# The head of a gated attention and expert layer, with the first decays ahead of the second gates and 22 unread products on TensorE

**Trace summary.** The page is one execution under the profiler, slowest core; times in us unless marked ns, Lnnn a source line. Parts: engine busy times, 40 slices in busy tenths (PEclk is TensorE's granted clock), DMA queues, the critical chain, the costliest instruction groups (busy, mean ns, idle before and its releaser), DMA issues. The chain is left out here.

```text
span 153.9 us, 4090 instructions
## 1 busy us (share of the span) xinstructions
PE 130.5 (85%) x1379; PEld 95.3 (62%) x1379; DVE 132.2 (86%) x511; ACT 82.2 (53%) x159; POOL 63.4 (41%) x129
## 2 busy tenths in 40 slices
PE   0384593579999998799999999978999999999991
PEld 0263483435775665355687767756777878778770
DVE  4699999679598889999989999999999997796773
ACT  3269198468044116727899805795873244744320
POOL 8319326198988568975923122426200000000000
PEclk9999567559999879999999999999999999999999
DMA  4999366021111002000000000000200020002002
GB/s 145 286 271 229 71 169 159 12 44 33 19 38 42 9 18 51 8 8 0 0 4 6 0 0 4 0 0 0 75 0 0 2 72 0 2 0 72 0 0 68
DMA packets 13284, 7.38 MB, mean 48 GB/s; under 512 B 1696, under 2 KB 12976, under 8 KB 13264
## 3 DMA queue, kind: packets, MB, share of 16 engines
q1 hardware_dynamic: 12816, 6.83, 18.2%
q10 hardware_dynamic: 448, 0.30, 0.6%
HBM read 4.83 MB, written 1.05 MB: 38 GB/s over the span
## 5 line engine op out<-in xcount | busy, mean ns | idle before, releaser
L1500 DVE SCALAR_TENSOR_TENSOR xs<-bank,comb,xs 128x128 f32<-128x128 f32 x128 | 35.9, 342 | 5.5 <-PE bank L1015 5.4
L1015 PEld LDWEIGHTS bank<-w,hh 128*128 128x128 f32 x280 | 35.5, 191 | 6.4 <-issue 1.6
L1015 PE MATMUL bank<-w,hh 128*128 128x128 f32 x280 | 37.3, 278 | 0.6 <-DVE xs L1500 0.4
L996 PE MATMUL bank<-xnT,w 128*128 128x512 f16 x120 | 31.5, 379 | 0.9 <-DVE hh L1481 0.9
L653 ACT ACTIVATE hh<-bank 128x512 f32<-128x512 f32 x36 | 21.0, 594 | 19.6 <-PE bank L996 19.4
L960 PEld LDWEIGHTS bank<-vx,ct 64*64 64x64 f32 x512 | 16.2, 134 | 4.3 <-issue 2.7
L960 PE MATMUL bank<-vx,ct 64*64 64x17 f32 x512 | 17.8, 208 | 0.2 <-DVE ct L1336 0.2
L996 PEld LDWEIGHTS bank<-xnT,w 128*128 128x128 f16 x120 | 11.3, 98 | 8.2 <-issue 1.7
L409 POOL TENSOR_TENSOR kw<-vx,tok 128x128 f32<-128x128 f32 x32 | 12.6, 425 | 5.8 <-DVE tok L1326 3.4
L916 PE MATMUL bank<-qblk,kT 128*64 128x512 f16 x96 | 14.2, 410 | 0.6 <-issue 0.4
L1336 DVE SCALAR_TENSOR_TENSOR ct<-bank,dd 128x512 f32<-128x512 f32 x16 | 10.9, 685 | 2.0 <-PE bank L916 1.6
(11 more groups left out here) (135 smaller groups left out, 232.6 us busy)
## 6 DMA issues: line engine op xcount, KB each, us to landing
xs<-in_x SPq DMA_DIRECT2D x4, 256.0 KB, 5.7
cx<-in_ctx SPq DMA_DIRECT2D x4, 256.0 KB, 6.0
qblk<-qT SPq DMA_DIRECT2D x32, 32.0 KB, 2.0
w<-in_w SPq DMA_DIRECT2D x2, 512.0 KB, 4.5
mr<-in_mr SPq DMA_DIRECT2D x2, 384.0 KB, 7.1
out<-xs SPq DMA_DIRECT2D x3, 256.0 KB, 2.3
gl<-in_gl SPq DMA_DIRECT2D x1, 384.0 KB, 5.3
mr<-pm SPq DMA_DIRECT2D x12, 8.0 KB, 1.9
```

The costliest lines, as they stand in the source:

```text
L996: ins = pe.matmul(pH[e % 2][:, :], w12[:, u, e], xnT2[:, f % 2, v], start=(i == 0), stop=(i == 2))
L1015: ins = pe.matmul(pO[n % 2][:, t * P:(t + 1) * P], hh[:, e, t * P:(t + 1) * P], w2[:, e], start=True, stop=True)
L1500: ins = V.scalar_tensor_tensor(ob[:, a], src[:, t * P:(t + 1) * P], comb[:, f % 2, t, e:e + 1], (ob if e else x2)[:, a], ALU.mult, ALU.add)
```

**Old kernel.**

- median of three runs: 155.16 us (155.11 to 156.23)
- the profiled execution's own time: 155.67 us
- its span: 153.9 us
- TensorE busy (matmul): 130.5 us, 85%
- VectorE busy: 132.2 us, 86%
- ScalarE busy: 82.2 us, 53%
- GpSimd busy: 63.4 us, 41%

**Reference program.**

```python
xn = layernorm(x)                                   # x, ctx: (8, 256, 128)
# per batch and head (8 heads of 16), q = xn, k = v = ctx
i = gate_in @ Wi.T + bi;  f = gate_in @ Wf.T + bf   # gate_in = concat(q, k, v)
csum = cumsum(log_sigmoid(f))
Dt   = where(tril, csum[i] - csum[j], -inf) + i[j]
m    = max_j(Dt);  D = exp(Dt - m)
Ct   = (q @ k.T) * D / 4
h    = (Ct @ v) / (max(|sum(Ct)|, exp(-m)) + 1e-6)
x    = x + layernorm_per_head(h) * gn_w + gn_b
# on layernorm(x): top 2 of 8 experts (silu, 128 wide) and a shared gated expert
x    = x + sum_e(comb_e * silu(xf @ w1_e) @ w2_e) + sigmoid(xf @ wg) * shared(xf)
```

**Patch.** The order of calls in the head is changed on every queue, three waits and one bank follow from it, one of the memsets of `qblk` is done by ScalarE as a copy with scale 0, and TensorE gets `keep_busy`: in four places a run of products of 512 columns into a bank, 22 in all, whose results are overwritten unread. `shift(3)` is added on GpSimd since ScalarE instead of VectorE now normalises group 3. Behind the head nothing changes.

```diff
--- before.py
+++ after.py
@@ -165,7 +165,7 @@
             return pH[t] if b < EARLY else pD[t]
 
         def scores_bank(b, t):
-            return pO[0] if b < EARLY and t else pS
+            return pO[1] if b < EARLY and t else pS
 
         QBANK = (pH[0], pO[0], pH[0], pO[0])
         CBANK = (pH[1], pO[1], pH[1], pO[1])
@@ -179,7 +179,8 @@
         m_in, q_in = sem("m_in"), [sem(f"q_in{i}") for i in range(B // 2)]
         outer_in, w1_in, out_done = sem("outer_in"), sem("w1_in"), sem("out_done")
         g_in = [sem(f"g_in{b}") for b in range(B)]
-        zeros_set, zeros_late, ones_set = sem("zeros_set"), sem("zeros_late"), sem("ones_set")
+        zeros_set, zeros_late, zeros_last, ones_set = sem("zeros_set"), sem("zeros_late"), sem("zeros_last"), \
+            sem("ones_set")
         stats1_ready, var1_ready, rstd1_ready = sem("stats1_ready"), sem("var1_ready"), sem("rstd1_ready")
         shift1_ready = [sem(f"shift1_ready{g}") for g in range(NG)]
         q_ready = [sem(f"q_ready{g}") for g in range(NG)]
@@ -260,7 +261,8 @@
 
             def q_planes(i, part):
                 if i % 2:
-                    sp.wait_ge(zeros_late, QB - 1)
+                    sp.wait_ge(zeros_late, 2)
+                    sp.wait_ge(zeros_last, 1)
                 else:
                     sp.wait_ge(zeros_set, 1)
                     sp.wait_ge(zeros_late, 1)
@@ -337,12 +339,12 @@
             load_norm()
             q_planes(0, 0)
             q_planes(0, 1)
+            m_rows(0)
+            m_row(0)
+            g_rows(0)
+            g_rows(1)
+            load_up()
             load_down()
-            load_up()
-            g_rows(0)
-            m_rows(0)
-            g_rows(1)
-            m_row(0)
             q_planes(1, 0)
             q_planes(1, 1)
             m_rows(1)
@@ -471,14 +473,14 @@
             G.memset(ti[0:C, 0, :, :], 0.0).then_inc(ones_set, 1)
             G.memset(gtok[:, :, :, COUNT[0]:ROW0[1] // H], 0.0).then_inc(ones_set, 1)
             clear_planes(1)
+            clear_planes(2)
             root(0)
             shift(0)
             root(1)
             root(2)
             shift(2)
-            clear_planes(2)
-            clear_planes(3)
             root(3)
+            shift(3)
             g_planes(0)
             weighted_values(0)
             weighted_values(1)
@@ -539,6 +541,11 @@
         def _(act):
             A = nc.scalar
 
+            def clear_last_planes():
+                act.wait_ge(consts_in, 16)
+                A.activation(qblk[:, QB - 1].rearrange("p a h s -> p (a h s)").bitcast(f32),
+                             one.to_broadcast([P, 2 * H * S // 2]), ACT.Copy, scale=0.0).then_inc(zeros_last, 1)
+
             def exp_table():
                 A.preload_act_table_set("natural_log_exp_and_others")
 
@@ -656,6 +663,7 @@
             act.dma_start(wg[0:H, :], wi_d).then_inc(gatew_in, 16)
             act.dma_start(wg[H:2 * H, :], wf_d).then_inc(gatew_in, 16)
             exp_table()
+            clear_last_planes()
             ctx_high(0)
             normalise(0)
             ctx_high(1)
@@ -665,23 +673,24 @@
             q_copy(0)
             centred(1)
             normalise(2)
+            magnitude(0)
+            softplus(0)
             q_high(1)
             ctx_high(3)
-            magnitude(0)
+            normalise(3)
             q_copy(1)
-            softplus(0)
             q_high(2)
+            factors(0)
             centred(2)
-            centred(3)
+            floor_factor(0)
             q_high(3)
             q_copy(2)
-            factors(0)
+            centred(3)
             q_copy(3)
-            floor_factor(0)
+            decay(0, 0)
+            decay(0, 1)
             magnitude(1)
             softplus(1)
-            decay(0, 0)
-            decay(0, 1)
             factors(1)
             decay(1, 0)
             decay(1, 1)
@@ -864,6 +873,7 @@
                 pe.wait_ge(em_ready, hf + 1)
                 if hf:
                     pe.wait_ge(vx_ready, NG)
+                    pe.wait_ge(ct_ready, scored[0])
                 else:
                     pe.wait_ge(wgT_copied, 1)
                 parts = [em[r, 0:P], em[r, P:S], wq[r, 0:P], wq[r, P:S],
@@ -907,7 +917,9 @@
                 elif b:
                     pe.wait_ge(ct_ready, TPB * (b - 1) + t + 1)
                 elif t:
-                    pe.wait_ge(gg_ready, 2)
+                    pe.wait_ge(vx_ready, NG)
+                if t and 1 <= b < EARLY:
+                    pe.wait_ge(tok_ready, 2)
                 scored[0] += 1
                 for i, (u, v) in enumerate(PAIR):
                     for half in range(2):
@@ -961,6 +973,10 @@
                                         ct[r, k, t, h, :], vx[r, b * TPB + t, h, :], start=True, stop=True)
                 ins.then_inc(intra_done, 1)
 
+            def keep_busy(n):
+                for _ in range(n):
+                    pe.matmul(pS[:, :], kT2[:, 0, 0:P], kT2[:, 0, 0:GRP * P], start=True, stop=True)
+
             def xn_turn(f):
                 pe.wait_ge(xn_ready, 2 * (f + 1))
                 if f == 0:
@@ -1007,9 +1023,10 @@
                     pe.wait_ge(acc_ready, n - 1)
                 elif n == 0:
                     pe.wait_ge(ffn_in, 16 * 4)
-                    pe.wait_ge(ct_ready, TPB * EARLY)
+                    pe.wait_ge(gg_ready, 2)
                 else:
                     pe.wait_ge(tok_ready, 2)
+                    pe.wait_ge(ct_ready, TPB * EARLY)
                 if n < NF * NS - 1:
                     for t in range(GRP):
                         ins = pe.matmul(pO[n % 2][:, t * P:(t + 1) * P], hh[:, e, t * P:(t + 1) * P], w2[:, e],
@@ -1035,20 +1052,24 @@
             turn_ctx(2)
             centre(1)
             gates(0, 0)
+            turn_gates(0)
             turn_q(1)
             turn_ctx(3)
-            turn_gates(0)
             turn_q(2)
+            keep_busy(10)
             gates(1, 1)
             centre(2)
+            turn_q(3)
+            keep_busy(4)
+            turn_factors(0)
             centre(3)
-            turn_q(3)
+            keep_busy(4)
             gates(1, 2)
             gates(1, 3)
-            turn_gates(1)
-            turn_factors(0)
+            keep_busy(4)
             pairs(0, 0)
             pairs(0, 1)
+            turn_gates(1)
             states(0)
             pairs(1, 0)
             pairs(1, 1)
@@ -1514,26 +1535,25 @@
             moments(2)
             ctx_low(1)
             q_low(0)
+            ctx_low(2)
+            gate_tokens(0)
             normalise(1)
-            ctx_low(2)
             stats(3)
-            gate_tokens(0)
             moments(3)
-            q_low(1)
-            ctx_low(3)
             forget(0)
-            normalise(3)
             cumulate(0)
-            q_low(2)
             log_gate(0)
             running_max(0)
+            q_low(1)
+            m_high(0)
+            m_low(0)
+            max_of_decay(0)
+            q_low(2)
+            ctx_low(3)
             q_low(3)
-            m_high(0)
+            token_factors(0)
             gate_tokens(1)
-            max_of_decay(0)
-            m_low(0)
             forget(1)
-            token_factors(0)
             cumulate(1)
             split_router()
             log_gate(1)
```

**After the run.** Slower: a run takes 4.8% more time than it did.

The changed kernel took 164.01 us (162.54 to 165.19), the kernel before 155.35 us beside it: ratio 1.0476, 95% interval 1.0411 to 1.054. The profiled execution took 164.34 us, its span is 162.5 us. The change made the kernel 4.8% slower. A time is the median of all executions, and a ratio compares only those within 1.5% of the fastest of their kernel, so the two need not agree to the last tenth.

A forecast was written before the change was run, and what follows sets the result against it. TensorE, busy past 60 us, was taken to pass on any gain in the head: 0.7 + 0.8 = 1.5 us from second gates and wait, perhaps 0.5 us from the clock, about 2 us; 153.1 us, 151.0 to 155.7 us.

The forecast's parts named there:

- Whatever the head gives up should arrive at the end: Past 60 us TensorE is busy without a gap worth naming, so time saved in the head should shorten the kernel.
- The wide products should lift the clock, perhaps 0.5 us: In the head, 22 products of 0.22 us fill TensorE's waits and lift its near-half clock for later work: perhaps 0.5 us.
- The first part is ready 5 us sooner: In the head, memsets moved, first gates turned at once: first running maximum some 5 us sooner, last plane about 22.5 us.
- The second gates gain 0.7 us, and the wait for the first states, 0.8 us, goes: Second scan begins near 29.3 us instead of 29.99; VectorE loses its 0.8 us wait for first states: 1.5 us together.
- its sentence on the other side: Half-clock wide products and later weight loads delay the second scan 2.5 us: 157.5 us; slower by over 1% given 0.12.

**Why the prediction was wrong.**

The forecast was 153.1 us, in a range of 151.0 to 155.7 us; the changed kernel took 164.01 us against 155.35 us for the kernel before.

**The main cause.** TensorE did some 14 us of work at half its clock, because the change lets it run ahead and then stand: 5.59 us in front of the products between chunks, which need the masked states from VectorE, and 0.95 us in front of the second transposition of the factors, which now waits for the bank of the second scores. The granted clock fell to half at about 34.2 us and stayed there to about 51.2 us, and behind the first stand TensorE was busy nearly all of that time. From 40 to 48 us it did 80 products where the kernel before did 142, and 32 narrow products took 1.89 us instead of 1.11. In the kernel before the clock had risen at about 35.3 us, at the end of a stretch of pair and state products, just before the same work, and it stayed full up to about 52 us. The number that shows it: in the changed kernel with 24 unread products in the first stand the time was 163.55 us, with 8 more in the second 157.88 us. With the first stand filled and the second removed by giving the second scores their old bank, which the second turn of factors does not use, it was 157.03 us. With the second stand alone removed in this way it was 164.6 us. So filling or removing both stands gives back about 6 us, and either alone next to nothing.

**"Whatever the head gives up should arrive at the end."** The forecast gave this because TensorE has no gap worth naming past 60 us. This step failed. It took the body as work of a fixed length. Its length depends on the clock with which TensorE enters it, and that on what the head leaves ahead of it. Of the 8.6 us by which the span grew, 6.2 us arose between the first weighing of scores by the decays (about 37 us) and the scores of batch 2 (53 us), and 1.3 us behind them.

**"The wide products should lift the clock, perhaps 0.5 us."** The 22 unread products of 512 columns did lift it in the head: the mean up to 36 us was 0.97, and 0.82 without them. In this kernel that was worth nothing: without them it took 163.82 us. They ended at 27.9 us, ahead of the stands that mattered. That a stand further down would take the clock away again was not looked for, though the forecast itself held both of its sides: pair products 5 us sooner, second gates hardly sooner. When work is pulled ahead on one engine and its next input is not, a hole is left about as long as the pull.

**"The first part is ready 5 us sooner."** Right in its mechanism. GpSimd's two memsets ran beside the normalisation on VectorE; with one ahead of GpSimd's square roots and the other on ScalarE, the normalisation took 1.11 instead of 4.35 us. The last plane was done at 22.17 us, forecast at 22.5, before at 27.86. The Trainium skill, in "SBUF — State Buffer", section "SBUF: two separate sides", says that VectorE in its two-port modes and GpSimd share a pair of ports as an exclusive lock, which one holds for a whole instruction while the other waits; by that page the long normalisation was such a block. The traces agree: one of its four instructions took 3.78 us beside memsets of 3.54 us, and each took 0.34 us when the memsets had gone from beside it. The pair products, forecast at 26.3 us, came at 27.82 us, right behind the last four wide products; without the wide ones they came at 26.54 us.

**"The second gates gain 0.7 us, and the wait for the first states, 0.8 us, goes."** The wait went, but the rest was mis-sized: the second scan (the running sum of the second part) began at 30.92 us, against 29.3 forecast and 29.99 before. Behind it VectorE stood 1.18 us for the router's weights, now asked for at 27.62 us instead of 19.80 us. Instead of 1.5 us gained, the first weighing of scores came 1.2 us later, at 37.76 us. Part of that is scatter between executions: in the five other kernels that keep this order of the head on VectorE it began at 35.91 to 36.83 us, and in the kernel before at 36.58 us. In none of them was the 1.5 us gained. The forecast named the wait for the weights in its sentence on the other side (157.5 us). It stands in the trace, but its removal gave nothing that can be measured: with the router's split moved behind the first weighings the kernel took 163.96 us.

**What is left without the clock.** With the clock full from 36 to 56 us the changed head gives 157.03 us, 1.0031 (0.9959 to 1.0102) of the kernel before. So even then the pulled-ahead first part brings nothing that can be measured. The first weighing of scores began there at 36.71 us, where the kernel before had it at 36.58 us: what the first part won in time was lost again in the wait for the second. Which of its parts would bring something by itself was not tried.

**What to carry to other kernels.**

Before one part of a pipeline is pulled ahead, look for the next input of the engine that comes early: if that isn't pulled ahead too, the engine stands there. On TensorE a stand can cost more than its length: here the removal of one of 1.79 us gave back 5.7 us with eight unread products in its place. Read the granted clock and the number of products in each window beside the busy time, since at half clock TensorE looked fully busy (8.00 of 8 us). Products that only fill helped here only when they stood in both holes in front of the narrow work; 22 of them earlier brought nothing. And they only gave back what the change had lost: no kernel tried was faster than the kernel before.

**What the runs showed of the hardware.**

Here the clock, once down, did not come back merely because TensorE was busy. In the changed kernel with the first stand filled it was at 0.51 and 0.50 in two windows of 8 us in which TensorE was busy 8.00 of 8 us, with narrow products of 17 columns and scores by turns; with the clock full the same kind of work ran on without a fall from 40 to 48 us. So whether one short stand was there decided which level this work got for most of its length, and with it 5.7 us.

The Trainium skill, in "TensorE: Matmul & The Clock Gate", section "What's actually happening", says that "the default state is throttled, and activity releases the throttle", and gives two levels, 1.2 and 2.4 GHz. The two levels agree with these traces (0.50 and 1.00). If the busy time of the trace is taken for the activity, the traces do not agree: 8.00 of 8 us busy went with 0.50.

The falls seen here came late: in the changed kernel TensorE stopped at 31.1 us and the clock was full for 3 us more, and with the first stand filled it fell 1.5 us after the short stand had ended. Why a stand of 1.79 us was followed by a fall and one of 1.09 us was not stays open; the work around the two also began at other times after the last rise.

A fall also came without such a stand. In the kernel before the clock fell at about 52.4 us and was at half until about 55.8 us, although TensorE was busy 7.72 of the 8 us from 48 to 56 us and its longest wait there was 0.28 us. So removing the stands kept the clock full over this work, but the runs do not show everything that lowers it; the two later low stretches of the changed kernel, at 65 to 73 us and around 91 us, were not traced to a cause.
